# Second attention of a fused transformer block: first rows moved by three engines, maxima rows sent by GpSimd, value pieces placed behind a step's maxima

## The edit

The loads of the output projection go to the end of SyncE's list. The first group's rows are issued by three engines: keys' high parts by SyncE, queries' high parts by ScalarE, all low parts by GpSimd, with semaphores of their own. ScalarE issues its first eight moves after the fourth chunk instead of the second, and the next eight after the eighth chunk instead of the fourth. The sends of the maxima (`fold_in`) move from SyncE to GpSimd, one step behind the fold and behind that step's cut. TensorE's first three units wait for four, six and eight low parts in place of eight each. In a step, TensorE does the max units ahead of the value products.

```diff
+        first_lows_in = [[ak.sem(f"lows_in{half}{i}") for i in range(2)] for half in range(2)]
@@ block.sync
-                sp.dma_start(wp_raw[:, :, :], w_proj).then_inc(wp_in, 16)
-                sp.dma_start(out_bias[:, :], b_proj.broadcast_to([P, E])).then_inc(wp_in, 16)
-
-                def first_group(half, landed):
+                def first_keys(half, landed):
                     cols = slice(half * C, (half + 1) * C)
-                    sp.wait_ge(qk_lo_out, 2 * half + 1)
-                    for p in range(2):
-                        for r in range(2):
-                            row_move(sp, p, r, qst, 1, q_lo[0], cols, landed[p])
                     sp.wait_ge(qk_hi_out, 2 * half + 2)
                     for p in range(2):
                         for r in range(2):
                             for k in range(2):
                                 row_move(sp, p, r, kst, k, f32(k_hi[0]), cols, landed[p])
-                    sp.wait_ge(qk_lo_out, 2 * half + 2)
-                    for p in range(2):
-                        for r in range(2):
-                            row_move(sp, p, r, kst, 2, k_lo[0], cols, landed[p])
...
-                first_group(0, early_in)
-                first_group(1, pair_in)
-                pair(2)
-                fold_in(0)
-                pair(3)
-                pair(4)
-                pair(5)
-                fold_in(1)
-                pair(6)
-                pair(7)
-                for k in range(2, 8):
-                    fold_in(k)
+                first_keys(0, early_in)
+                first_keys(1, pair_in)
+                for p in range(2, HB // 2):
+                    pair(p)
+                sp.dma_start(wp_raw[:, :, :], w_proj).then_inc(wp_in, 16)
+                sp.dma_start(out_bias[:, :], b_proj.broadcast_to([P, E])).then_inc(wp_in, 16)
@@ block.gpsimd
+                def first_lows(half, landed):
+                    cols = slice(half * C, (half + 1) * C)
+                    pool.wait_ge(qk_lo_out, 2 * half + 1)
+                    for p in range(2):
+                        for r in range(2):
+                            row_move(pool, p, r, qst, 1, q_lo[0], cols, landed[p])
+                    pool.wait_ge(qk_lo_out, 2 * half + 2)
+                    for p in range(2):
+                        for r in range(2):
+                            row_move(pool, p, r, kst, 2, k_lo[0], cols, landed[p])
+
+                def fold_in(k):
+                    g, c = TASKS[k]
+                    pool.wait_ge(parts_out, k + 1)
+                    for i in range(GH):
+                        r = i % 2
+                        pool.dma_start(f32(qst[64 * r + KM:64 * r + KS, 2 * g + i // 2, c * C:(c + 1) * C]),
+                                       rows_m[k % 2][2 * i:2 * i + 2, :]).then_inc(folded[k], 16)
+
+                for half in range(2):
+                    first_lows(half, first_lows_in[half])
                 split_max(0)
+                fold_in(0)
                 for s in range(NU):
                     if masked_key(s):
                         cut(s)
+                    if s - 1 in fold_step:
+                        fold_in(fold_step[s - 1])
                     if s in fold_step:
                         split_max(fold_step[s])
@@ block.scalar
-                    if n == 1:
+                    if n == 3:
                         first_queries(0, early_in)
-                    if n == 3:
-                        first_queries(1, pair_in)
+                first_queries(1, pair_in)
...
-                    if s == 4:
+                    if s == NU // 4:
                         act.wait_ge(wp_in, 32)
@@ block.tensor
-                        pe.wait_ge(qk_lo_out, 8)
+                        pe.wait_ge(qk_lo_out, 4 + 2 * turn.index(unit))
...
-                            pe.wait_ge(early_in[pair] if k == 0 else pair_in[2 * TASKS[k][0] + pair], 16 * 12)
+                            if k < 2:
+                                pe.wait_ge((early_in, pair_in)[k][pair], 16 * 8)
+                                pe.wait_ge(first_lows_in[k][pair], 16 * 4)
+                            else:
+                                pe.wait_ge(pair_in[2 * TASKS[k][0] + pair], 16 * 12)
...
                     if s < NU:
                         scores_t(s)
+                        for i in beside(s):
+                            max_scores(i)
                     if s in pv_step:
                         times_v(*pv_step[s])
-                    if s < NU:
-                        for i in beside(s):
-                            max_scores(i)
```

## The program it belongs to

```python
x = x + attn_a(layernorm(x))          # 16 heads of 128, not causal
x = x + ffn(layernorm(x))             # 16 experts, top 2, and a shared expert
x = x + attn_b(layernorm(x))          # 16 heads of 16, causal: the stage of the change
x = x + ffn(layernorm(x))

def attn_b(x, w_attn, b_attn, w_proj, b_proj):      # T = 1024, E = 256, H = 16, hd = 16
    q, k, v = split(x @ w_attn + b_attn)            # to (H, T, hd)
    q, k = rope(q), rope(k)                         # table by head, folded into the weights
    scores = where(causal, q @ k.T, -inf)
    attn = softmax(scores) * E ** -0.5
    return (attn @ v) @ w_proj + b_proj
```

## Baseline

| | |
|---|---|
| median of 3 runs | 1219.17 us |
| the profiled execution | 1209.56 us |
| its span | 1207.8 us |
| PE busy | 1074.0 us (89%) |
| DVE busy | 846.2 us (70%) |
| ACT busy | 627.4 us (52%) |
| POOL busy | 359.1 us (30%) |
| stage of the change (projection to the last key unit) | 873.7 to about 1050 us |

### Its profile

One profiled execution on the slowest core, in us unless ns is written; L12 is line 12 of the kernel. 1 busy time (PEld: TensorE's weight loads), 2 busy tenths in 40 slices (PEclk: granted clock), 3 DMA queues, 4 the chain that ended last, 5 costly groups with the idle time before them and its releaser, 6 DMA issues. The chain is left out here.

```text
span 1207.8 us, 22897 instructions
## 1 busy us (share of the span) xinstructions
PE 1074.0 (89%) x7488; PEld 887.0 (73%) x7488; DVE 846.2 (70%) x1878; ACT 627.4 (52%) x1152; POOL 359.1 (30%) x361
## 2 busy tenths in 40 slices
PE   4899999999999999999999957899376889767995
PEld 4799999999999999999999957555363333366553
DVE  5578777877877787787787764676647575365675
ACT  3566656655655665666566523365112567622661
POOL 4333313312432331342233222633101122325231
PEclk9899999999999999999999986899776899968998
DMA  7900000000000000000000018232235300064234
GB/s 211 188 19 14 4 11 14 13 0 13 13 0 13 13 13 0 13 13 0 0 0 1 1 58 286 85 96 75 77 83 95 54 2 2 2 266 109 76 92 131
DMA packets 38740, 65.18 MB, mean 54 GB/s; under 512 B 6358, under 2 KB 29750, under 8 KB 37526
## 3 DMA queue, kind: packets, MB, share of 16 engines
q1 hardware_dynamic: 34326, 53.36, 16.6%
q0 software_dynamic: 3840, 10.51, 2.5%
q10 hardware_dynamic: 512, 0.53, 0.2%
HBM read 39.95 MB, written 17.87 MB: 48 GB/s over the span
## 5 line engine op out<-in xcount | busy, mean ns | idle before, releaser
L448 ACT ACTIVATE a_pt_hi<-a_t_ps 128x512 fp32r<-128x512 f32 x256 | 139.3, 596 | 108.0 <-PE a_t_ps L649 107.6
L525 DVE TENSOR_REDUCE a_neg_max<-a_s_ps 128x1 f32<-128x1024 f32 x128 | 156.1, 1219 | 37.4 <-PE a_s_ps L175 37.1
L533 DVE TENSOR_TENSOR a_pt_lo<-a_t_ps,a_pt_hi 128x512 fp32r<-128x512 f32 x256 | 164.1, 682 | 8.0 <-ACT a_pt_hi L448 1.0
L173 PE MATMUL a_pv_ps<-a_pt_hi,a_v_hi 128*128 128x256 f32 x512 | 154.6, 302 | 1.0 <-DVE a_ot_lo L539 1.0
L502 DVE CUSTOM_DVE_ANT_0 a_junk<-a_qkv 128x128 f32<-128x128 f32 x256 | 99.0, 387 | 78.7 <-ACT a_qkv L412 72.5
L339 POOL TENSOR_TENSOR a_rrms<-a_msq,a_minus_half 128x8 f32<-128x8 f32 x32 | 52.5, 1640 | 333.4 <-DVE a_msq L509 333.4
L436 ACT ACTIVATE a_probs<-a_s_ps,a_neg_max 128x1024 f32<-128x1024 f32 x128 | 143.6, 1122 | 4.1 <-DVE a_neg_max L525 4.1
L175 PE MATMUL a_pv_ps<-a_pt_hi,a_v_lo 128*128 128x256 f32 x512 | 144.3, 282 | 0.0
L174 PE MATMUL a_pv_ps<-a_pt_lo,a_v_hi 128*128 128x256 f32 x512 | 144.1, 281 | 0.0
L412 ACT ACTIVATE a_qkv<-a_mm_ps 128x384 f32<-128x384 f32 x124 | 61.0, 492 | 154.8 <-PE a_mm_ps L175 154.8
L649 PE MATMUL a_t_ps<-m_ident,a_probs 128*128 128x128 f32 x1024 | 133.0, 272 | 0.1
(11 more groups left out here) (257 smaller groups left out, 2393.6 us busy)
## 6 DMA issues: line engine op xcount, KB each, us to landing
moe_w_sb<-in_w SPq DMA_DIRECT2D x8, 1408.0 KB, 11.6
sorted_rows_moe<-a_blank SPq DMA_DIRECT2D x8, 771.0 KB
moe_xg<-sorted_rows_moe SPq DMA_DIRECT2D x48, 128.5 KB, 2.1
a_w_raw<-in_w_qkv SPq DMA_DIRECT2D x16, 384.0 KB, 3.0
moe_w_sb<-in_w2a SPq DMA_DIRECT2D x2, 2048.0 KB, 23.6
moe_rows<-results SPq DMA_DIRECT2D x16, 256.0 KB, 4.9
a_wo_raw<-in_w_o SPq DMA_DIRECT2D x1, 2048.0 KB
moe_w_sb<-in_w2b SPq DMA_DIRECT2D x2, 768.0 KB, 24.1
```

The costliest lines, as they stand in the source:

```text
L173: nc.tensor.matmul(out, w_hi, x_hi, start=start, stop=False, **kw)
L448: nc.scalar.activation(pt_hi[J % 2][:, 4 * a:4 * a + 4, (t % 2) * P:(t % 2 + 1) * P], t_ps[a][:, :, :], ACT.Copy).then_inc(p_hi_out, 1)
L525: nc.vector.tensor_reduce(neg_max[:, q:q + 1], s_ps[q][:, :], AX.X, ALU.max, negate=True).then_inc(s_max, 1)
L533: nc.vector.tensor_tensor(pt_lo[t // 2 % 2][where], t_ps[a][:, :, :], f32(pt_hi[t // 2 % 2][where]), ALU.subtract).then_inc(p_lo_out, 1)
```

## Timing with the edit

The edit saved 0.58% of the run time.

The kernel took 1210.94 us (median of 20 runs, 1203.69 to 1217.16) against 1217.87 us before (20 runs, 1212.48 to 1222.3): a ratio of 0.9942, 95% interval 0.9925 to 0.9959, some 7 us faster. The two profiled executions are not the ones to judge by: 1211.29 us after, 1209.56 us before. They say where time moved, and that a good part of it hangs on the clock.

A forecast was written before the change was run, and what follows sets the result against it. TensorE was taken as held by moves and folds in the second attention's first third. Gains of 5, 3, 4 and 5 us (17) minus 7 us for later folds gave net 10 us: 1209 us, range 1198 to 1220.

The forecast's parts named there:

- The start: Start of the second attention, up to the first max unit: rows leave earlier, first eight landing near 888; 5 us gained.
- a better clock: First dozen units of the second attention, run at half clock before: shorter idle, so the clock falls less; 3 us gained.
- The second task's send: Second task's fold, sent at 934.83 behind a pair in SyncE's list: GpSimd sends it soon after the fold; 4 us gained.
- Fewer holes between 914 and 940 us: Stretch 914 to 940, 17.34 us of PE at clock 0.57: pairs issued sooner leave fewer holes; 5 us gained.
- the 17 of the forecast: Pair moves of the second attention: all pairs are issued some 17 us sooner.
- The folds of tasks 2 to 4: Between copy and matmul, GpSimd sends after another exponential and cut: TensorE stalls 2 to 3 us three times; 7 us lost.
- the way to a slower kernel: GpSimd issues of about 2 us beside busy VectorE, early folds costing 6 us or more: about 1226 us; slower has chance 0.12.
- The order of max units and value products: TensorE's steps: the new order gives nothing that can be priced, as TensorE is nearly full there.

## Looking back

### Why the prediction was right, and which of its steps were wrong

The forecast was 10 us faster, 1209 us within 1198 to 1220; measured were 7 us and 1210.94 us. **The main cause of the gain is the early start.** With the first rows issued by three engines and the projection's loads put last, and nothing else changed, the kernel took 1212.96 us against 1218.69 (ratio 0.9954, interval 0.9930 to 0.9978); the whole change has 0.9942. The sends by GpSimd and the new order of products together add little to that: the kernel with rows and order but SyncE's sends has 0.9959, and its interval overlaps the change's. No run separated the pieces of the early start. The trace of the kernel before shows ScalarE's own issues (7.25 and 5.00 us) on the path to VectorE's last low part, which ends at 893.32 us, right ahead of the first max unit at 893.47; what the moved loads gave is not shown.

- **The start, forecast 5 us and 3 us more from a better clock.** ScalarE no longer spends 7.25 us issuing before it empties its third chunk. From the first projection matmul to the first exponential the three profiled kernels with the old start needed 40.0, 40.9 and 41.4 us, the five with the new one 32.9 to 39.4, on average 36.0: 4.8 us less, where 8 were forecast in all. The better clock came in some executions only. In two of the five (32.9 and 33.6 us) it stayed at 1.00 from 895 to 905 us; in the other three (36.6, 37.5 and 39.4 us), the profile of the change among them, it was 0.50 from 895 to 900 us, as before. The idle ahead of the first max unit does not tell them apart: 1.46 and 1.56 us in the first two, 1.54, 1.20 and 2.86 us in the others.

- **The second task's send, forecast 4 us.** Right by the traces. From the first exponential of the first task to that of the second, the four profiled kernels in which SyncE sends behind the pairs took 25.5 to 26.3 us, the four in which GpSimd sends took 20.8 to 22.1 us. TensorE's wait there fell from 6.59 to 2.29 us.

- **Fewer holes between 914 and 940 us, forecast 5 us.** Wrong as a gain of clock. TensorE is fuller there, 21.75 us instead of 17.34, but the granted clock went from 0.57 to 0.50. The other pairs' moves did start sooner (889.39 against 901.68 us, 12 us and not the 17 of the forecast). What is gained in this stretch is the second send, already counted.

- **The folds of tasks 2 to 4 (the copies of their maxima, which their first key units wait for), forecast as stalls of 2 to 3 us each, 7 us in all.** The size was about right under the old order, the path was wrong. With GpSimd's sends alone the kernel took 1224.61 us against 1218.69, a ratio of 1.0032, some 4 us slower although the second task had gained 4 to 5 us; as an estimate, the sends cost some 8 us. But one GpSimd issue takes 0.5 us (2.0 us for four), not the 0.95 us estimated from its indirect DMAs, nor the 2 us named in the forecast as the way to a slower kernel, and no key unit of these tasks waited for a send. What waits is the value product: GpSimd does the causal cuts too, its next cut stands behind the four sends, and with the old order TensorE waited for it four times, 1.5 us in all. That the sends of tasks 2 to 7 are what costs was shown by one exchange: with all sends on GpSimd and the old order the kernel took 1215.90 us (ratio 0.9985, interval 0.9961 to 1.0009); with tasks 2 to 7 sent by SyncE and nothing else changed it took 1207.88 us (0.9918, interval 0.9892 to 0.9945). The page "DMA: Bandwidth & Descriptors" of the Trainium skill, section "Issuing engine by pattern", gives plain loads and stores to SyncE and calls the SyncE and ScalarE path generally faster. The traces do not bear out "faster" for the issue (0.61 us each by SyncE, 0.51 by GpSimd); they do bear out SyncE as the place for these sends, for another reason: what else stands in the issuer's list.

- **The order of max units and value products, forecast as worth nothing.** Right alone (1218.94 against 1218.69 us), wrong in this change. With it the kernel went from a ratio of 0.9985 to 0.9942, some 5 us: while the cut is late, TensorE does max units. In the changed kernel no wait for a cut is left. In its stead the max units wait for ScalarE's exponentials to free slots, 8.4 us in 15 waits between 945 and 1045 us, while the key units' waits for VectorE's maxima (6.1 us in 11 waits in the kernel before) are gone and those for the maxima's parts fall from 4.4 to 2.3 us. Where the cuts are on time these nearly balance, and the order gives nothing.

So the sum was better than its terms. Of the 13 us forecast for the start and for the stretch from 914 to 940 us, 4.8 came, as the better clock (8 of the 13) came in some executions or not at all. The order, put at nothing, gave back some 5 of the 8 us that the sends cost. These misses partly cancelled, and that the sum came within 3 us is in part luck.

**The part of the clock.** The 8.0 us between the kernels with all and with two sends on GpSimd are more than 1.5 us of waits. The mean granted clock over their timed runs was 0.9278 and 0.9335. As an estimate, with the clock at either 1.00 or 0.50, a mean lower by 0.0057 is 0.0114 of 1215 us, or 13.9 us, more at 1.2 GHz, which costs at most half of that, 6.9 us; with the 1.5 us that covers the difference. That the late cuts bring the lower clock is not shown. In the two profiled executions (spans of 1214.1 and 1206.2 us) 5.8 us of the difference lie between the first projection matmul and the first exponential (39.4 against 33.6 us), where the two kernels do not differ, and 3.0 us between the second task's first exponential and the last one of the stage (119.6 against 116.6 us), where the exchange acts. So the exchange is worth 8 us by the timed runs and some 3 us by the one pair of traces.

The page "TensorE: Matmul & The Clock Gate" of the Trainium skill, Part 1, says that the low clock is the default state and that activity lifts it. The kernel before agrees at the start of the stage: TensorE stood idle for 7.07 us ahead of the first max unit, and the clock went from 0.99 (885 to 890 us) to 0.50 (890 to 895 us). For short waits the traces go both ways. With the sends alone, a wait of 0.41 us for a cut was followed by matmuls at half speed, and two tasks took 26.2 and 27.5 us instead of 22.3; with all sends and the old order a wait of 0.34 us at the same place was not. And with the rows alone the clock was 0.66 from 965 to 970 us, where no cut is late. Which gap brings the fall is not settled. In the kernel before, the stretch from 1035 to 1040 us has only 3.11 us of TensorE and keeps a clock of 1.00; in the changed one, 1020 to 1025 us has 2.93 us, and from 1025 the clock is 0.50. No run isolated a gap by itself.

What stays open, too: whether the best of these kernels, 0.9918, is truly better than the change, 0.9942, or than the early start alone, 0.9954; their intervals overlap.

### What to carry to other kernels

Before moving DMA issues to an idle-looking engine, read what else stands in its list and who waits for that: 2 us of issues on GpSimd cost nothing that the traces show where it was free (tasks 0 and 1, a gain of 4 to 5 us at the second task), and the same issues cost 8 us by the timed runs where a causal cut stood behind them. Split such a move by phase rather than all or nothing: here GpSimd sends while SyncE's list is still full of pair moves, and SyncE sends once it is through with them. And test the parts of a change in pairs as well as alone: the new order was worth 0 us alone and 5 us beside the sends.

### What the runs showed of the hardware that was not expected

- A plain GpSimd issue of 4 KB (2.01 us for four) or 32 KB (2.09 us for four) takes 0.5 us, less than SyncE's 0.61; its indirect ones take 0.95 us in the same kernel.
- A wait of TensorE of 0.3 to 0.4 us for a cut was followed at once by half clock with the sends alone (0.41 us at 965.46 us, the next matmuls at half speed) and not with all sends and the old order (0.34 us at 960.76 us, clock 1.00 from 955 to 1000 us).
- Nearly the same idle ahead of the first max unit, 1.46 to 1.56 us, left the clock at 1.00 from 895 to 900 us in two executions and at 0.50 in a third. The three kernels have the same code up to there.
- Two executions of one kernel differ by up to 13 us (1203.69 to 1217.16), and the longer ones have the lower mean clock (0.923 at 1217.16 us, 0.936 at 1203.69). One profile of each kernel would have shown a change 1.7 us slower, not 7 us faster.
